# Projection in two passes with its preparation moved into earlier stages, and a finer order at the seam between attention and experts

### What is the reference?

```python
def _L2_cond_ref(x, mask, g_norm, Wq, Wkv, q_scale, k_scale, null_kv, null_attn_bias, w0, b0, g0, ...):
    xn = ln(x, g_norm)
    q = (xn @ Wq).reshape(b, n, HEADS, DIM_HEAD).transpose(0, 2, 1, 3)      # 16 heads of 64
    kv = xn @ Wkv                                                          # one key and value head for all
    k, v = (kv[..., :DIM_HEAD], kv[..., DIM_HEAD:])
    k = jnp.concatenate([nk, k], axis=1); v = jnp.concatenate([nv, v], axis=1)
    q = l2norm(q) * q_scale;  k = l2norm(k) * k_scale                      # layer 0: q * DH ** -0.5 instead
    sim = jnp.einsum('bhid,bjd->bhij', q, k) * SCALE
    attn_bias = rel_pos_bias(n, w0, b0, g0, w1, b1, g1, w2, b2, q.dtype)   # layer 0: read from memory
    ...  # causal mask and key mask
    attn = jax.nn.softmax(sim, axis=-1)
    out = jnp.einsum('bhij,bjd->bhid', attn, v)
    return ln(out @ Wout, g_out)

def _L3_cond_ref(hidden_states, g, wt, wg, w_gate, w_up, w_down, sw_gate, sw_up, sw_down):
    logits = (x @ wt.T + logits_g / GE_TEMP) / (1.0 + 1.0 / GE_TEMP)
    topk_w, topk_idx = jax.lax.top_k(jax.nn.softmax(logits, axis=-1), K)   # 2 of 8 experts, normalised
    gp = _leaky(jnp.einsum('th,ehm->etm', x, w_gate))
    y_all = jnp.einsum('etm,emh->eth', gp * jnp.einsum('th,ehm->etm', x, w_up), w_down)
    y = (y_all[topk_idx, jnp.arange(T)[:, None], :] * topk_w[..., None]).sum(1)
    return y + _leaky(hidden_states @ sw_gate) * (hidden_states @ sw_up) @ sw_down

x = x + L0(x);  x = x + L1(x);  x = x + L2(x);  x = x + L3(x)
```

### Which lines change?

The statistics of x and the scaling of the projection weights leave the projection phase. For the first projection they go into setup, for the second into the last chunk of the experts before it (twelve tiles of sixteen; the last four tiles' statistics stay in the projection phase, behind the first four norms). The projection runs in two passes: transposes with keys and values of all 16 tiles, then the queries of all 16 tiles, with the key splitting on VectorE during the queries and the key transposes after query tiles 5, 7, 9 and 11. The loops over the tiles are unrolled. GpSimd fills the constant rows of the key operand and of the second query operand during the projection; the latter were filled at the start of attention. In the tail phase the first half's norm goes to ScalarE (one scaled and shifted copy per tile), the second half's gain product from VectorE to GpSimd, and the gathers, weight splits and routing of the first chunk are interleaved in another order; GpSimd makes the low part of the first chunk before it takes the second half's reciprocal root.

```diff
+def token_stats(nc, link, keep, lo, hi):
+    for t in range(lo, hi):
+        link.did(nc.vector.bn_stats(keep["x_st"][:, t, :], keep["x"][:, t, :]))
...
+def token_variances(nc, dve, link, keep, lo, hi):
+    dve.wait_ge(link.sem, link.n)
+    cut = slice(lo, hi)
+    stats_to_mean_var(nc, link, keep["x_st"][:, cut, :], hi - lo, keep["x_mean"][:, cut], keep["x_var"][:, cut],
+                      keep["x_tmp"][:, cut]).then_inc(keep["var_ready"], 1)
...
+def scale_weights(nc, link, keep, prod, c):
+    wq, wkv, g_in, nk = (keep["proj"][n] for n in ("wq", "wkv", "g_in", "nk"))
+    heads = lambda s: s.rearrange("p (h d) -> p h d", d=DH)
+    link.did(nc.vector.tensor_scalar(wkv[:, c, 0:KV], wkv[:, c, 0:KV], g_in[:, c:c + 1], None, ALU.mult))
+    link.then(nc.vector.tensor_scalar(wq[:, c, :], wq[:, c, :], g_in[:, c:c + 1], None, ALU.mult))
+    link.then(nc.vector.tensor_tensor(heads(prod[:, :]), heads(wq[:, c, :]), nk[:, :].unsqueeze(1).to_broadcast([P, HEADS, DH]), ALU.mult))
+    link.then(nc.vector.tensor_reduce(wkv[:, c, KV:KV + HEADS], heads(prod[:, :]), AX.X, ALU.add))
...
+            pool.wait_ge(var_ready, norms + 2)
+            token_rstd(nc, keep, 0, TILES)
...
+                    dve.wait_ge(w_in, keep["proj"]["loaded"])
+                    dve.wait_ge(x_in, 16)
+                    token_stats(nc, link, keep, 0, TILES)
...
+                    token_variances(nc, dve, link, keep, 0, TILES)
...
+            null_key_first(nc, link, keep, False, None)
+            for c in range(KC):
+                scale_weights(nc, link, keep, prod, c)
...
         @block.sync
         def _(sp):
-            sp.wait_ge(w_in, loaded)
             sp.wait_ge(keep["table_stored"], 16)
...
+            nc.gpsimd.memset(kb[DH:P, :].bitcast(F32), 0.0).then_inc(cleared, 1)
+            if known < TILES:
+                pool.wait_ge(var_ready, norms + 1)
+                pool.wait_ge(cleared, 1)
+                token_rstd(nc, keep, known, TILES)
+                pool.wait_ge(rstd_ready, norms + 1)
+            for j in range(2):
+                pool.wait_ge(cleared, 1 + j)
+                nc.gpsimd.memset(qb[j][DH:P, :].bitcast(F32), 0.0).then_inc(cleared, 1)
+            pool.wait_ge(cleared, 3)
+            for j in range(2):
+                last = nc.gpsimd.memset(qb[j][DH:DH + 1, :].bitcast(F32), 1.0)
+            last.then_inc(cleared, 1)
...
-            with dve.Fori(0, TILES) as t:
-                nc.vector.bn_stats(st[:, bass.ds(t, 1), :], keep["x"][:, bass.ds(t, 1), :]).then_inc(dve_did, 1)
-            dve.wait_ge(dve_did, link.tally.expect(TILES))
-            stats_to_mean_var(nc, link, st, TILES, mean[:, :], var[:, :], tmp[:, :]).then_inc(var_ready, 1)
...
+            def norm(t):
+                if t >= XN:
+                    dve.wait_ge(turned, t - XN + 1)
+                nc.vector.tensor_scalar(xn[t % XN][:, :], keep["x"][:, t, :], mean[:, t:t + 1], rstd[:, t:t + 1],
+                                        ALU.subtract, ALU.mult).then_inc(xn_ready, 1)
+            def gather(t):
+                dve.wait_ge(kv_ready, t + 1)
+                nc.vector.tensor_scalar(kv[:, t, :], kp[t % 2][:, 0:KV + HEADS], 1.0, None, ALU.mult).then_inc(kv_read, 1)
...
+            for t in range(XN):
+                norm(t)
+            if known < TILES:
+                token_stats(nc, link, keep, known, TILES)
+                token_variances(nc, dve, link, keep, known, TILES)
+            for t in range(TILES):
+                gather(t)
+                if t + XN < TILES:
+                    if t + XN == known:
+                        dve.wait_ge(rstd_ready, norms + 1)
+                    norm(t + XN)
+            dve.wait_ge(kv_read, TILES + 2)
+            keys_first()
+            query_norms(0)
+            keys_split()
+            keys_low()
+            query_norms(1)
+            values()
+            query_norms(2)
+            null_scores()
+            query_norms(3)
+            mask_row()
+            for k in range(4, TILES):
+                query_norms(k)
+                if k in K_AT:
+                    move_keys(K_AT[k])
...
+            for t in range(TILES):
+                move(t)
+            for k in range(TILES):
+                keep_queries(k)
...
-            turn(0, 0)
-            turn(1, 1)
-            with pe.Fori(0, TILES // 2 - 1) as pair:
-                t0 = pair * 2
-                for j in range(2):
-                    project(t0 + j, j)
-                    turn(t0 + j + 2, j)
-            project(TILES - 2, 0)
-            project(TILES - 1, 1)
-            pe.wait_ge(k_ready, 1)
-            pe.wait_ge(q_read, TILES + 2)
-            for i in range(TILES // 4):
...
+            turn(0)
+            turn(1)
+            for t in range(TILES):
+                if t + 2 < TILES:
+                    turn(t + 2)
+                keys_and_values(t)
+            for k in range(TILES):
+                queries(k)
+                if k in K_AT:
+                    turn_keys(K_AT[k])
...
-            for j in range(2):
-                nc.gpsimd.memset(qb[j][DH:P, :].bitcast(F32), 0.0).then_inc(consts, 1)
-            pool.wait_ge(consts, 2)
-            for j in range(2):
-                last = nc.gpsimd.memset(qb[j][DH:DH + 1, :].bitcast(F32), 1.0)
-            last.then_inc(consts, 1)
-            pool.wait_ge(consts, 3)
...
-            for k in range(2):
+            def rstds(k):
                 cut = slice(k * HALF, (k + 1) * HALF)
                 pool.wait_ge(var_ready, norms + k + 1)
                 nc.gpsimd.tensor_tensor(rstd[:, cut], var[:, cut], keep["minus_half"][:, cut], ALU.pow).then_inc(rstd_ready, 1)
+            rstds(0)
             split_x(0, 0, False)
-            pool.wait_ge(normed, 3)
-            nc.gpsimd.tensor_tensor(keep["x"][:, HALF:, :], keep["x"][:, HALF:, :], y[:, :, :], ALU.add).then_inc(x_final, 1)
+            rstds(1)
+            pool.wait_ge(normed, 4)
+            y_seen = y_half
+            by_four = lambda s: s.rearrange("p (a t) d -> p a t d", t=4)
+            for at in range(2):
+                last = nc.gpsimd.tensor_tensor(y_seen[:, at], y_seen[:, at], g_out[:, :].unsqueeze(1).to_broadcast([P, 4, DIM]), ALU.mult)
+            last.then_inc(normed, 1)
+            pool.wait_ge(normed, 5)
+            nc.gpsimd.tensor_tensor(by_four(keep["x"][:, HALF:, :]), by_four(keep["x"][:, HALF:, :]), y_seen, ALU.add).then_inc(x_final, 1)
             chunks_loop(pool, lambda c, j, last: None if last else split_x(c + 1, 1 - j, last))
+            if ahead_too:
+                pool.wait_ge(var_ready, norms + 3)
+                nc.gpsimd.tensor_tensor(nk2[:, 1:2], nk2[:, 0:1], keep["minus_half"][:, 0:1], ALU.pow).then_inc(rstd_ready, 1)
+                pool.wait_ge(var_ready, norms + 4)
+                token_rstd(nc, keep, 0, TILES - CT)
...
+            def ahead_of_projection(u):
+                if u == 0:
+                    dve.wait_ge(w_in, keep["proj"]["loaded"])
+                    null_key_first(nc, link, keep, True, nk2)
+                if u == 1:
+                    dve.wait_ge(rstd_ready, norms + 3)
+                    null_key_last(nc, link, keep, nk2)
+                if u in (2, 4):
+                    scale_weights(nc, link, keep, prod, u // 2 - 1)
+                if u in (1, 3, 5):
+                    token_stats(nc, link, keep, (u // 2) * CT, (u // 2 + 1) * CT)
+                if u == 6:
+                    token_variances(nc, dve, link, keep, 0, TILES - CT)
+            def shifts(k):
+                cut = slice(k * HALF, (k + 1) * HALF)
+                dve.wait_ge(rstd_ready, norms + k + 1)
+                link.then(nc.vector.tensor_tensor(tmp[:, cut], mean[:, cut], rstd[:, cut], ALU.mult))
+                nc.vector.tensor_scalar(tmp[:, cut], tmp[:, cut], -1.0, None, ALU.mult).then_inc(normed, 1)
             variances(0)
-            cut = slice(0, HALF)
-            wide_of = lambda s: s[:, cut].unsqueeze(2).to_broadcast([P, HALF, DIM])
-            link.then(nc.vector.tensor_tensor(y[:, :, :], y[:, :, :], wide_of(mean), ALU.subtract))
-            link.then(nc.vector.tensor_tensor(y[:, :, :], y[:, :, :], gains, ALU.mult))
-            dve.wait_ge(rstd_ready, norms + 1)
-            link.then(nc.vector.tensor_tensor(y[:, :, :], y[:, :, :], wide_of(rstd), ALU.mult))
-            link.then(nc.vector.tensor_tensor(keep["x"][:, cut, :], keep["x"][:, cut, :], y[:, :, :], ALU.add))
+            split_weights(0, "gate")
+            shifts(0)
+            split_weights(1, "up")
+            gather(HALF)
+            stats(HALF)
+            dve.wait_ge(normed, 2)
+            link.then(nc.vector.tensor_tensor(y[0][:, :, :], y[0][:, :, :], gains, ALU.mult))
+            gather(HALF + 1)
+            stats(HALF + 1)
+            link.then(nc.vector.tensor_tensor(keep["x"][:, 0:HALF, :], keep["x"][:, 0:HALF, :], y[0][:, :, :], ALU.add))
             stage(0, 0).then_inc(staged, 1)
```

(94 more changed lines are left out.)

260 lines of the change are left out of this document (125 added, 135 removed).

### Where does the old version spend its time?

The page is one execution under the profiler, slowest core; times in us unless marked ns, Lnnn a source line. Parts: engine busy times, 40 slices in busy tenths (PEclk is TensorE's granted clock), DMA queues, the critical chain, the costliest instruction groups (busy, mean ns, idle before and its releaser), DMA issues. The chain is left out here.

```text
span 1929.5 us, 36189 instructions
## 1 busy us (share of the span) xinstructions
PE 1624.0 (84%) x12252; PEld 1327.0 (69%) x12252; DVE 1173.8 (61%) x2731; ACT 878.6 (46%) x1928; POOL 465.9 (24%) x460
## 2 busy tenths in 40 slices
PE   3394999999999997799949649999999998868897
PEld 2153777787778776677735338878888787757786
DVE  4513666666666626777773526666666664557776
ACT  1131666666666621222214226666676665122222
POOL 1103243333333210200000164444354420110000
PEclk9697999999999999899979769999999999989999
DMA  2496133323323230000000001111111112200000
GB/s 89 52 101 117 53 98 92 111 84 96 91 89 95 88 102 4 24 1 1 1 1 0 2 37 50 45 50 38 52 56 42 52 39 57 73 0 12 12 1 23
DMA packets 53161, 97.95 MB, mean 51 GB/s; under 512 B 5826, under 2 KB 32082, under 8 KB 53076
## 3 DMA queue, kind: packets, MB, share of 16 engines
q1 hardware_dynamic: 53076, 96.84, 19.2%
HBM read 85.03 MB, written 11.80 MB: 50 GB/s over the span
## 5 line engine op out<-in xcount | busy, mean ns | idle before, releaser
L1122 DVE CUSTOM_DVE_ANT_0 attend_sim<-attend_s,attend_bias,attend_ns 128x384 f32<-128x384 f32 (+7 forms) x384 | 312.1, 813 | 259.6 <-PE attend_s L935 182.0
L1059 ACT ACTIVATE attend_sim<-attend_sim,attend_nmax 128x1024 f32<-128x1024 f32 (+7 forms) x512 | 395.4, 774 | 49.7 <-DVE attend_nmax L1122 41.2
L942 PE MATMUL attend_t<-keep_ident,attend_sim 128*128 128x128 f32 x2304 | 344.2, 277 | 27.4 <-ACT attend_sim L1059 23.9
L942 PEld LDWEIGHTS attend_t<-keep_ident,attend_sim 128*128 128x128 f32 x2304 | 267.9, 141 | 93.2 <-ACT attend_sim L1059 65.0
L1054 ACT ACTIVATE attend_pt<-attend_t 128x512 f32<-128x512 f32 (+3 forms) x384 | 187.8, 489 | 268.5 <-PE attend_t L942 266.3
L935 PE MATMUL attend_s<-layer_ka,attend_qa 128*128 128x512 f32 (+2 forms) x768 | 274.1, 411 | 35.8 <-DVE attend_nmax L1122 23.5
L976 PE MATMUL attend_o<-attend_pt,layer_v 128*64 128x128 f32 x4608 | 282.2, 277 | 7.5 <-DVE attend_pt L1100 5.8
L976 PEld LDWEIGHTS attend_o<-attend_pt,layer_v 128*64 128x64 f32 x4608 | 252.2, 138 | 30.4 <-issue 30.1
L935 PE MATMUL attend_s<-layer_kb,attend_qb 128*128 128x512 f32 (+2 forms) x768 | 227.2, 350 | 0.0
L1100 DVE COPY attend_pt<-attend_t 128x512 f32<-128x512 f32 (+3 forms) x384 | 211.6, 551 | 5.0 <-PE attend_t L942 3.8
L935 PEld LDWEIGHTS attend_s<-layer_ka,attend_qa 128*128 128x128 f32 x768 | 126.3, 191 | 79.1 <-DVE attend_nmax L1122 43.0
(11 more groups left out here) (222 smaller groups left out, 2514.1 us busy)
## 6 DMA issues: line engine op xcount, KB each, us to landing
attend_rows<-scratch SPq DMA_DIRECT2D x32, 512.0 KB
bias_table<-early_table SPq DMA_DIRECT2D x1, 9216.0 KB, 95.6
attend_bias<-in_fside_16xSxS SPq DMA_DIRECT2D x8, 1024.0 KB, 6.1
keep_square<-bias_table SPq DMA_DIRECT2D x8, 1024.0 KB, 5.0
attend_bias<-in_fside_16xSxS SPq DMA_DIRECT2D x8, 896.0 KB, 4.9
attend_bias<-in_fside_16xSxS SPq DMA_DIRECT2D x8, 768.0 KB, 6.0
attend_bias<-bias_table SPq DMA_DIRECT2D x8, 768.0 KB, 4.3
attend_bias<-in_fside_16xSxS SPq DMA_DIRECT2D x8, 640.0 KB, 4.2
```

The source lines that it names most:

```text
L942: last = nc.tensor.transpose(t_ps[slot_of(g)][:, u * P:(u + 1) * P], sim[m % RING][:, (first + u) * P:(first + u + 1) * P], ident[:, :])
L1059: nc.scalar.activation(sim[m % RING][:, 0:width], sim[m % RING][:, 0:width], ACT.Exp, bias=nmax[:, t:t + 1], scale=-1.0, accum_out=rsum[:, ...
L1122: nc.vector.tensor_tensor_reduce(sim[m % RING][:, 0:width], s_ps[short][:, 0:width], tile, -1.0, ns0[:, t:t + 1], ALU.add, ALU.min, nmax[: ...
```

### How long did it take before?

| | |
|---|---|
| time of the kernel, median of 3 | 1924.23 us (1923.03 to 1928.28) |
| the profiled execution's own time | 1931.31 us |
| its span in the trace | 1929.5 us |
| PE busy | 1624.0 us (84%) |
| DVE busy | 1173.8 us (61%) |
| ACT busy | 878.6 us (46%) |
| POOL busy | 465.9 us (24%) |
| granted TensorE clock, mean of the span | 0.941 |

### What happened to the run time?

Faster: a run takes 2.9% less time than it did.

| | before | after |
|---|---|---|
| time of the kernel, median | 1926.26 us (1923.03 to 1930.95, 4 runs) | 1871.93 us (1867.45 to 1874.83, 4 runs) |
| ratio | | 0.9714, 95% interval 0.9682 to 0.9746 |
| span in the trace | 1929.5 us | 1872.4 us |
| PE / DVE / ACT / POOL busy | 1624.0 / 1173.8 / 878.6 / 465.9 us | 1622.7 / 1170.8 / 889.8 / 482.3 us |
| granted TensorE clock | 0.941 | 0.956 |

What follows compares the result with a forecast made beforehand. The prediction took four seams where TensorE stands still as what changes: 10 us (first projection) + 26 us (second) + 20 us (seams) = 56 us off 1924, 1868 us; it said 1870 us, range 1852 to 1892 us.

Steps and rivals of the forecast that it cites:

- the second projection, with what the last expert chunk gives back: Second projection: 35 us off and 7 us of fills more, 16 us returning in the last expert chunk; net 26 us.
- the seams had 20 us: Two seams from attention to experts: shorter waits of TensorE, 10 us each, 20 us in all.
- the term of 10 us: First projection: about 5.5 us of preparation and work behind the last tile, 5 us for fills; together 10 us.
- The key work of the second projection: Behind its last tile: of 22.9 us, about 5 us of key transposes and 3 us of drain remain.
- The fills moved into the projection: Start of attention: 7.2 us of fills go; 5 us in the first layer, where bias may gate, 7 us in the second.
- both terms: 20.1 us before the second projection's first norm go; 16 us of statistics and weight work return in the last expert chunk.
- three waits of TensorE: Seams to the experts: of 7.29, 6.51 and 8.37 us, the first mostly stays, the second goes, the third shrinks.
- the second (6.51 us, for GpSimd's low part): Seam to the experts: TensorE's wait for the low part queued behind the second root on GpSimd goes.
- The strongest way to slower: Low clock in both projections, 32 us each, last chunk stalled, no seam gain: about 1932 us; chance of slower 0.03.

### Why was the prediction right?

The kernel got faster because stretches in which TensorE stood still became shorter: its busy time stayed (1624.0 and 1622.7 us), and the span fell by 57.1 us. Experiments isolate two large parts of nearly the same size. One is the key work of the second projection, which now runs on VectorE while TensorE multiplies queries: with the key work put behind the queries again the kernel took 1890.2 us against 1871.9 us, and the second projection took 15.0 us longer. The other is the new order at the two seams to the experts: with the old order there the kernel took 1889.7 us, and each seam with its first chunk took 8.6 us longer, 17 us in all. Next comes the earlier start of the first attention, 13.7 us in the two traces.

The predicted 1870 us and the measured 1871.9 us agree, and the direction was given with a chance of 0.95. That they agree so closely is in part luck, for the terms missed in both directions. The first projection had 10 us and gave 13.7 us; the second projection, with what the last expert chunk gives back, had 26 us and gave 24 to 26.5 us; the seams had 20 us and gave 17 us.

**The first projection: mechanism right, size too small.** The prediction said that the phase can't end before the bias table has landed, so that most of what is taken out of it buys nothing. That held: the phase ended at 167.1 us after the change, TensorE's last query product had ended near 151 us, and with an eighth of the table stored the first scores came 13.6 us earlier. Undoing the overlap of the key work changed nothing in this phase, 94.6 us from its first norm in both kernels. The step that failed is the term of 10 us, which measured 13.7 us: the phase ended 7.0 us earlier where it had 5.5 us, and from there to the first score product it took 6.7 us less where it had 5 us. It had assumed that the table would be issued 2 us later, because setup takes on the statistics. These (5.3 us) fitted into a wait of VectorE for TensorE that had been 8.0 us long; the table was issued 0.4 us later and took as long (94.3 and 94.4 us of waiting). GpSimd's wait for the first bias was 1.7 us, not the 2.2 us that the term leaves for it.

**The key work of the second projection: right.** The prediction took 15 us off behind the last tile of the second projection, since the key work would run beside the queries, and putting the key work back there cost 15.0 us.

**The fills moved into the projection: about right in the first layer, wrong in the second.** The change moves GpSimd's fills of constant rows, 7.2 us, from the start of attention into the projection. With them put back the first attention lost 6.3 us, where the prediction had 5. In the second layer the prediction took 7 us off for them and charged nothing; there putting them back cost only 1.6 us, because the key pass (from the first norm to the first key operation) fell from 23.1 to 17.4 us. While GpSimd fills, a VectorE norm of 256 elements a row takes up to 1.76 us there, and 1.97 us in the first projection, in place of 0.41 us, and ends with the fill or just behind it. The Trainium skill, on the page "GPSIMD Engine Reference", section Specifications, lists the SBUF interfaces of GpSimd as shared with VectorE, with contention for VectorE instructions in a two-port mode or with two SBUF inputs. The trace agrees for the norms (one tensor in, SBUF to SBUF), which were held, while the copies out of the accumulators between them kept their 0.3 us. For two SBUF inputs it agrees beside a tensor product of GpSimd (a 128x4 sum took 2.31 us in place of 0.15 us) but not beside a fill: with the preparation put back a product of two SBUF tensors kept its 1.23 us beside one. The Trainium skill's page "VectorE: DVE Perf Modes", section "Mode 2×_2P — use both read ports for one tensor", has that mode need SBUF operands and a single tensor input; the held norms are of that form.

**The preparation moved into the expert chunk: both terms near, their net open.** The prediction took 20.1 us off in front of the second projection's first norm and gave 16 us back in the last expert chunk, since VectorE's own chain sets the pace of the units there (a unit is one step of that chunk, from one low part of the hidden values to the next). The first was right (20.2 us), the second a little high: the last chunk took 59.1 us after the change, 47.4 us before, and 45.6 us with the preparation put back into the projection. The kernel before with only GpSimd's order at the seam changed had 45.2 us, so 12 to 14 us were given back. The timelines show why it is given back almost whole. One unit in the kernel before, on VectorE, 4.38 us from low part to low part with only 0.70 us of idle time:

```profile
972.35 0.69 DVE L1363 TENSOR_TENSOR moe_hid_l<-moe_hid,moe_hid_h 128x512 fp32r<-128x512 f32 x1 [0.70 <-ACT moe_hid_h L1460]
972.96 1.65 DVE L1376 SCALAR_TENSOR_TENSOR moe_acc<-moe_yp,moe_pick,moe_acc 128x256 f32<-128x256 f32 x4
974.53 0.68 DVE L1357 TENSOR_TENSOR moe_leaky<-moe_gate,moe_low 128x512 f32<-128x512 f32 x1
975.34 0.69 DVE L1361 TENSOR_TENSOR moe_hid<-moe_up,moe_leaky 128x512 f32<-128x512 f32 x1
976.73 0.69 DVE L1363 TENSOR_TENSOR moe_hid_l<-moe_hid,moe_hid_h 128x512 fp32r<-128x512 f32 x1 [0.70 <-ACT moe_hid_h L1460]
```

and one after the change that has a weight block to scale:

```profile
946.37 1.65 DVE L1467 SCALAR_TENSOR_TENSOR moe_acc<-moe_yp,moe_pick,moe_acc 128x256 f32<-128x256 f32 x4
947.94 0.28 DVE L183 TENSOR_SCALAR weights_wkv<-weights_wkv,weights_g_in 128x128 f32<-128x128 f32 x1
948.14 0.75 DVE L184 TENSOR_SCALAR keep_square<-keep_square,weights_g_in 128x1024 f32<-128x1024 f32 x1
948.92 1.23 DVE L185 TENSOR_TENSOR moe_prod<-keep_square,weights_nk 128x1024 f32<-128x1024 f32 x1
950.18 1.22 DVE L186 TENSOR_REDUCE weights_wkv<-moe_prod 128x16 f32<-128x1024 f32 x1
951.43 0.69 DVE L1448 TENSOR_TENSOR moe_leaky<-moe_gate,moe_low 128x512 f32<-128x512 f32 x1
```

The scaling stands in the chain with no idle time on either side, 3.5 us for the block. Putting the whole preparation back cost 1.9 us in the three stretches that it touches, though the whole span was 1.6 us shorter, and its time (ratio 0.9748 against 0.9714) allows for 0 to 6 us more. The fills of GpSimd then ran beside the preparation and held its scalings for some 3.6 us, and the key pass behind it, with no fill beside its norms, was 6.1 us shorter. So the two moves are not additive.

**The seams to the experts: size near, reason wrong in one of its three waits.** The prediction gave 10 us to each, and the seams measured 9.9 and 9.8 us, of which 1.3 and 1.2 us are given back in the first chunk. It counted three waits of TensorE, and took the second (6.51 us, for GpSimd's low part) as a term. With GpSimd's order alone changed in the kernel before the wait vanished, one of 6.05 us stood a unit later, and the seams got only 2.0 and 2.4 us shorter, about what VectorE saved on one small sum that GpSimd's low part had held (2.31 us in place of 0.15 us). What set the seam was VectorE, which in the kernel before came to the first hidden product 61.4 us after the first gather, behind a wait of 4.12 us for ScalarE's copies of the second half; after the change it came there after 49.6 us. Some of that is spent again in front of the first down product, where VectorE waits 3.17 us for ScalarE and its low part takes 2.41 us beside GpSimd's product. The new order takes work off VectorE: two of the four products over half of x in the first half's norm went to ScalarE, and the gain product of the second half to GpSimd. This last is read from the timelines and wasn't undone piece by piece.

**The strongest way to slower didn't come.** It had TensorE at its low clock (0.5) through both projections, a stalled last chunk and no gain at the seams. The granted clock was 0.91 in the first projection after the change and 0.93 in the second: 0.78 in its key pass and 0.99 behind it. The time given for it, 1932 us, is 1868 us and twice 32 us; that still holds the 20 us of the seams, without which it would be 1952 us.

Not explained by the change are about 3 us: the two attentions were 2.2 and 0.8 us shorter, and among the kernels whose attention is the same the first one took 529.9 to 532.8 us.

### What carries over to other kernels?

Before work is moved out of a phase, ask what ends the phase: with a 94 us transfer behind it, the first projection had its engines done about 20 us sooner and ended 7.0 us sooner. Work moved into a busy loop is hidden only if its engine has idle time in the loop's chain; a TensorE that is 93% busy says nothing when VectorE's chain of 4.4 us sets the pace. A wait of the busiest engine counts only if something behind it comes earlier when it goes; one small edit of the old kernel tells.

### What was not expected of the hardware?

What holds VectorE up beside GpSimd depends on the kind of instruction on both. Beside GpSimd's fills (1.8 to 1.9 us each) VectorE's SBUF-to-SBUF norm took up to 1.97 us in place of 0.41 us, and a scaling of 128x128 weights 1.85 us in place of 0.28 us; a product of two SBUF tensors kept its 1.23 us. Beside GpSimd's tensor products and sums, which read two tensors (2.4 to 4.9 us), such operations of two SBUF tensors were held as well: a 128x4 sum took 2.31 us in place of 0.15 us, and a low part 3.00 us in place of 0.69 us. Each ended with the GpSimd instruction or up to 0.6 us behind it. VectorE instructions with an operand in PSUM kept their times (0.3 us copies, 0.68 us products). A product of two SBUF tensors also kept its time beside a power of GpSimd, which took 3.62 us for 8 columns; in the kernel before, first beside it and then with GpSimd idle:

```profile
733.46 3.62 POOL L1279 TENSOR_TENSOR moe_rstd<-moe_var,keep_minus_half 128x8 f32<-128x8 f32 x1 [19.28 <-DVE moe_var L133]
735.62 2.29 DVE L1414 TENSOR_TENSOR moe_y<-moe_y,keep_g_out 128x2048 f32<-128x2048 f32 x1
737.94 2.29 DVE L1416 TENSOR_TENSOR moe_y<-moe_y,moe_rstd 128x2048 f32<-128x2048 f32 x1
```

and, in the same kernel, the low part beside GpSimd's sum:

```profile
787.13 4.50 POOL L1282 TENSOR_TENSOR keep_x<-keep_x,moe_y 128x2048 f32<-128x2048 f32 x1 [11.09 <-DVE moe_y L1437]
789.18 3.00 DVE L1363 TENSOR_TENSOR moe_hid_l<-moe_hid,moe_hid_h 128x512 fp32r<-128x512 f32 x1 [0.69 <-ACT moe_hid_h L1460]
```
